# Edge stage: ranges that begin at any tile, and low features made between two one-hots

**Profile.** The page is one execution under the profiler, slowest core; times in us unless marked ns, Lnnn a source line. Parts: engine busy times, 40 slices in busy tenths (PEclk is TensorE's granted clock), DMA queues, the critical chain, the costliest instruction groups (busy, mean ns, idle before and its releaser), DMA issues. The chain is left out here.

```text
span 3353.6 us, 54508 instructions
## 1 busy us (share of the span) xinstructions
PE 2892.3 (86%) x14050; PEld 1918.6 (57%) x14051; DVE 2326.2 (69%) x5320; ACT 1457.1 (43%) x2896; POOL 79.9 (2%) x118
## 2 busy tenths in 40 slices
PE   5999999998599989778996997999976999878885
PEld 2444444444365656457775664677654777656674
DVE  5888888888222222389996345777766999679995
ACT  2444455555110001055564114666644666545553
POOL 0000000101000000000000001000000000000000
PEclk9999999999799999889997998999997999989997
DMA  2122333333333333334312533000004432143311
GB/s 72 56 79 87 105 106 105 116 114 122 131 118 110 121 110 117 99 127 126 123 57 70 166 111 67 0 0 0 0 5 156 128 121 76 55 146 119 119 48 39
DMA packets 198713, 304.22 MB, mean 91 GB/s; under 512 B 33301, under 2 KB 176068, under 8 KB 198628
## 3 DMA queue, kind: packets, MB, share of 16 engines
q1 hardware_dynamic: 186900, 256.75, 24.6%
q0 software_dynamic: 11728, 46.45, 3.8%
HBM read 255.14 MB, written 47.98 MB: 90 GB/s over the span
## 5 line engine op out<-in xcount | busy, mean ns | idle before, releaser
L1356 PE MATMUL ps<-h_att,t_p 125*125 125x257 f32 x3750 | 861.2, 388 | 97.4 <-DVE t_p L1313 78.0
L1356 PEld LDWEIGHTS ps<-h_att,t_p 125*125 125x125 f32 x3750 | 691.3, 189 | 259.5 <-DVE t_p L1313 137.4
L1210 ACT ACTIVATE t_e<-t_rrow,q 125x625 f32<-125x625 f32 x375 | 306.0, 816 | 344.5 <-DVE t_x L1301 337.4
L532 PE MATMUL ps<-marks,low_hot 125*128 125x504 f16 (+1 forms) x1638 | 320.2, 316 | 56.6 <-DVE marks L417 54.0
L478 ACT ACTIVATE r_e<-ps 125x512 f32<-125x512 f32 x273 | 163.5, 599 | 397.1 <-PE ps L521 397.1
L1313 DVE SCALAR_TENSOR_TENSOR t_p<-t_x,t_counts 125x625 f32<-125x625 f32 x375 | 302.3, 806 | 37.9 <-PE ps L1356 26.7
L1301 DVE TENSOR_TENSOR t_x<-t_e 125x625 f32<-125x625 f32 x375 | 301.4, 804 | 37.7 <-ACT t_e L1212 33.6
L749 PE MATMUL ps<-parts_a,a_ring 125*125 125x512 f16 x1250 | 282.1, 383 | 47.3 <-DMA g_bias<-in_L_gnn_b 47.3
L417 DVE TENSOR_SCALAR marks<-t_iota,begin,key 125x1050 f16<-125x1050 uint16 x546 | 300.9, 551 | 0.1
L1212 ACT ACTIVATE t_e<-t_rrow,q_slope 125x625 f32<-125x625 f32 x375 | 300.6, 802 | 0.0
L538 PE MATMUL ps<-r_e,dst_hot 125*42 125x257 f32 x1092 | 293.3, 391 | 0.0
(11 more groups left out here) (246 smaller groups left out, 4113.2 us busy)
## 6 DMA issues: line engine op xcount, KB each, us to landing
a_ring<-a_dram SPq DMA_DIRECT2D x100, 781.2 KB, 4.3
m_masks<-m_dram SPq DMA_DIRECT2D x75, 781.2 KB, 6.1
t_counts<-a_dram SPq DMA_DIRECT2D x75, 781.2 KB, 4.5
ea<-in_eaT SPq DMA_DIRECT2D x274, 125.0 KB, 2.1
a_dram<-a_out POOLq DMA_DIRECT2D x25, 781.2 KB, 3.7
m_dram<-m_out POOLq DMA_DIRECT2D x25, 781.2 KB, 4.0
gi_staged<-in_L_gnn_w SPq DMA_DIRECT2D x10, 512.0 KB, 5.6
xs<-in_x POOLq DMA_DIRECT2D x1, 3125.0 KB, 35.0
```

The costliest lines, as they stand in the source:

```text
L532: mm = pe.matmul(k.ps[:, 3 * h + m, 0:(end - c) * W], low_hot[:, i, :], marks[:, i, c * W:end * W], start=(first and i == 0 and m < 2), st ...
L1210: act.activation(e[:, m, 0, :], rrow[:, 0].rearrange("p j n -> p (j n)"), ACT.Exp, bias=k.q[:, c:c + 1])
L1356: mm = pe.matmul(k.ps[0:P, j, 0:D + 1], p[:, p_slot(c), j, :], k.h[:, c, :], start=(c == 0), stop=(c == NB - 1))
```

**Old kernel.**

| what | value |
| --- | --- |
| time, median of 3 runs | 3360.55 us |
| the profiled execution | 3355.24 us, its span 3353.6 us |
| busy, share of the span | PE 86%, VectorE (DVE) 69%, ScalarE (ACT) 43% |
| edge stage: first and last `r_e` | 34.0 us and 833.6 us of the span |
| window 300 to 500 us (of 200) | PE 184.16, DVE 166.10, ACT 100.19, granted clock 1.00 |
| one `marks`, one `low_hot` (DVE) | 551 ns, 252 ns, 546 of each |
| one low-feature operation (L395, DVE) | 417 ns, 274 of them |

**Reference program.**

```python
src = jax.random.randint(..., (50000,), 0, 3125)
dst = (3125 * jax.random.uniform(..., (50000,)) ** 2.0).astype(int32)   # then sorted, src with it
...
# layer 0, 1 and 3: sums over the edges of a destination
out = jax.ops.segment_sum(h[src] * weight[:, None], dst, n)
...
# layer 2
e = jax.nn.relu(ea @ ee_w1 + ee_b1) @ ee_w2 + ee_b2
agg = jax.ops.segment_sum(x[src] + e, dst, n)
```

**Patch.** Ranges by tile, and the place of the low features.

`stage_windows` now finds the first and the last tile that meet a sub-block, not the first and the last pair. The number of visits is half the number of tiles, rounded up, at least two, and a range is moved down where it would run past the last tile. A visit's two tiles are `tile` and `tile + 1`, with `tile` going up by two from the range's first, in a register of SyncE and one of VectorE. VectorE's order in a visit is changed: the low features were made after `dst_hot`, for the next visit; now they are made between the first and the second tile's `marks`, for the visit itself.

```diff
 # stage_windows
-        rows = k.ps[0:NS, 0, 0:4 * H].rearrange("p (s h) -> p s h", s=4)
+        rows = k.ps[0:NS, 0:2, 0:T * H].rearrange("p m (s h) -> p m s h", s=T)
...
-                dve.tensor_copy(pairs[:], pairs_i[:])
-                dve.drain()
-                dve.tensor_reduce(ext[:, 0:2], pairs[:], AX.X, ALU.min)
-                dve.tensor_reduce(ext[:, 2:4], pairs[:], AX.X, ALU.max)
+                dve.tensor_copy(tiles[:], tiles_i[:])
+                dve.drain()
+                dve.tensor_reduce(ext[:, 0], tiles[:], AX.X, ALU.min)
+                dve.tensor_reduce(ext[:, 1], tiles[:], AX.X, ALU.max)
...
-                dve.tensor_scalar(lohi[:, 0:1], lohi[:, 0:1], float(NPAIR), float(NPAIR - 2), ALU.add, ALU.min)
-                dve.drain()
-                dve.scalar_tensor_tensor(lohi[:, 1:2], lohi[:, 0:1], 2.0, lohi[:, 1:2], ALU.add, ALU.max)
-                dve.drain()
-                dve.tensor_tensor(lohi[:, 2:3], lohi[:, 1:2], lohi[:, 0:1], ALU.subtract)
+                dve.tensor_scalar(lohi[:, 0:1], lohi[:, 0:1], float(NTILE), None, ALU.add)
+                dve.drain()
+                dve.scalar_tensor_tensor(many[:], lohi[:, 1:2], 1.0, lohi[:, 0:1], ALU.add, ALU.subtract)
+                dve.drain()
+                whole(many[:], many[:], 2)
+                dve.drain()
+                dve.tensor_scalar(lohi[:, 1:2], many[:], 2.0, None, ALU.max)
+                dve.drain()
+                dve.tensor_scalar(many[:], lohi[:, 1:2], -2.0, float(NTILE), ALU.mult, ALU.add)
+                dve.drain()
+                dve.tensor_tensor(lohi[:, 0:1], lohi[:, 0:1], many[:], ALU.min)
                 dve.drain()
 # stage_edges, SyncE
+                    sp.reg_mov(tile, regs[FROM])
                     next_window(sp, regs, s + 1)
-                    with sp.Fori(lo, hi) as j:
-                        load(j)
+                    with sp.Fori(0, many) as _:
+                        t = sp.snap(done)
+                        at_tile = sp.snap(tile, min_val=0, max_val=NTILE - 2)
+                        sp.wait_ge(s_flo, t + 1)
+                        sp.wait_ge(s_fcopy, t + 1)
+                        sp.wait_ge(s_ea, t * 16 + 16)
+                        sp.dma_start(ea[:, bass.ds(t % 2, 1)].rearrange("p a e -> p (a e)"),
+                                     eaT[:, bass.ds(at_tile * P, 2 * P)]).then_inc(s_ea, 16)
+                        sp.reg_add(done, done, 1)
+                        sp.reg_add(tile, tile, 2)
 # stage_edges, VectorE
-                    def visit(j, first):
+                    def visit(first):
                         t = dve.snap(done)
-                        tile = [bass.ds(j * 2 + i, 1) for i in range(2)]
+                        n = dve.snap(first_tile, min_val=0, max_val=NTILE - 2)
+                        tile = [bass.ds(n + i, 1) for i in range(2)]
...
                         marks_of(0)
+                        low_features()
                         marks_of(1)
                         dve.wait_ge(s_acc, t + 1)
                         for i in range(2):
...
                         hot.then_inc(s_hot, 1)
                         dve.reg_add(done, done, 1)
-                        low_features()
+                        dve.reg_add(first_tile, first_tile, 2)
...
-                low_features()
                 sub_blocks(dve, body)
```

More of the change, by code:

```diff
@@ L35 @@
 KEY, FIRST_HIGH = 2600, 13
-MID, MAGIC = 62, 1.5 * 2 ** 23
+NTILE, MID, MAGIC = 2 * NPAIR, 62, 1.5 * 2 ** 23
 TAKEN = []
@@ L77, in stage_windows @@
         sb, sem = sb_of(nc, ctx), sem_of(nc, ctx)
[L78 to L82, removed]
+        H, T = NPAIR // 2, 4
+        tiles_i = sb("tiles_i", [H, T, P], I32)
+        tiles = sb("tiles", [H, T, P], F32)
+        ext = sb("ext", [H, 2, T], F32)
+        diag = sb("diag", [H, 2, T, H], F32)
         ones = sb("ones_w", [H, NS], F32)
@@ L85, in stage_windows @@
         limit = sb("limit", [NS, 2], F32)
[L86 to L90, removed]
+        tile_id = sb("tile_id", [NS, T, H], F32)
+        meets = sb("meets", [NS, T, H], F32)
+        cand = sb("cand", [NS, 2, T, H], F32)
+        lohi = sb("lohi", [NS, 2], F32)
+        many = sb("many", [NS, 1], F32)
+        lohi_i = sb("lohi_i", [NS, 2], I32)
         ids_i = sb("ids_i", [P, 2, 2 * NPAIR], I32)
@@ L100, in _ @@
             def _(sp):
-                sp.dma_start(pairs_i[:], dst.rearrange("(p a e) -> p a e", a=2, e=2 * P)).then_inc(s_in, 16)
+                sp.dma_start(tiles_i[:], dst.rearrange("(p a e) -> p a e", a=T, e=P)).then_inc(s_in, 16)
                 sp.dma_start(ids_i[:, 0], srcT).then_inc(s_ids, 16)
@@ L106, in _ @@
                 sp.wait_ge(s_out, 16)
-                sp.dma_start(k.windows[:, 0:3 * NS], k.windows_dram.rearrange("b s -> (b s)")[None, :]).then_inc(s_out, 16)
+                sp.dma_start(k.windows[:, 0:2 * NS], k.windows_dram.rearrange("b s -> (b s)")[None, :]).then_inc(s_out, 16)
                 sp.wait_ge(s_out, 32)
@@ L120, in _ @@
                           allow_small_or_imprecise_dtypes=True)
-                pool.iota(pair_id[:], pattern=[[1, 2], [2, H]], base=1, channel_multiplier=0,
+                pool.iota(tile_id[:], pattern=[[1, T], [T, H]], base=1, channel_multiplier=0,
                           allow_small_or_imprecise_dtypes=True)
@@ L145, in _ @@
                 dve.memset(ones[:], 1.0)
-                dve.memset(k.windows[:, 3 * NS:], 0)
+                dve.memset(k.windows[:, 2 * NS:], 0)
                 dve.wait_ge(s_in, 16)
-                dve.tensor_copy(pairs[:], pairs_i[:])
+                dve.tensor_copy(tiles[:], tiles_i[:])
                 dve.drain()
-                dve.tensor_reduce(ext[:, 0:2], pairs[:], AX.X, ALU.min)
-                dve.tensor_reduce(ext[:, 2:4], pairs[:], AX.X, ALU.max)
+                dve.tensor_reduce(ext[:, 0], tiles[:], AX.X, ALU.min)
+                dve.tensor_reduce(ext[:, 1], tiles[:], AX.X, ALU.max)
                 dve.wait_ge(s_tab, 1)
@@ L154, in _ @@
                 dve.drain()
-                for s in range(4):
-                    dve.tensor_scalar(diag[:, s, :], k.ident[0:H, 0:H], ext[:, s:s + 1], None, ALU.mult)
+                for m in range(2):
+                    for s in range(T):
+                        dve.tensor_scalar(diag[:, m, s, :], k.ident[0:H, 0:H], ext[:, m, s:s + 1], None, ALU.mult)
                 dve.drain().then_inc(s_diag, 1)
@@ L172, in _ @@
                 dve.wait_ge(s_row, 1)
-                dve.tensor_scalar(meets[:], rows[:, 2:4, :], limit[:, 0:1], None, ALU.is_ge)
+                dve.tensor_scalar(meets[:], rows[:, 1], limit[:, 0:1], None, ALU.is_ge)
                 dve.drain()
-                dve.scalar_tensor_tensor(meets[:], rows[:, 0:2, :], limit[:, 1:2], meets[:], ALU.is_lt, ALU.mult)
+                dve.scalar_tensor_tensor(meets[:], rows[:, 0], limit[:, 1:2], meets[:], ALU.is_lt, ALU.mult)
                 dve.drain()
-                dve.scalar_tensor_tensor(cand[:, 0], pair_id[:], float(NPAIR + 1), meets[:], ALU.subtract, ALU.mult)
-                dve.tensor_tensor(cand[:, 1], pair_id[:], meets[:], ALU.mult)
+                dve.scalar_tensor_tensor(cand[:, 0], tile_id[:], float(NTILE + 1), meets[:], ALU.subtract, ALU.mult)
+                dve.tensor_tensor(cand[:, 1], tile_id[:], meets[:], ALU.mult)
                 dve.drain()
@@ L195, in _ @@
                 pe.wait_ge(s_diag, 1)
-                for s in range(4):
-                    mm = pe.matmul(rows[:, s, :], ones[:, :], diag[:, s, :], start=(s == 0), stop=True,
-                                   skip_group_check=True)
+                for m in range(2):
+                    for s in range(T):
+                        mm = pe.matmul(rows[:, m, s, :], ones[:, :], diag[:, m, s, :], start=(s == 0), stop=True,
+                                       skip_group_check=True)
                 mm.then_inc(s_row, 1)
@@ L215, in stage_edges @@
     B_HI, B_LO = EDIM, 96
-    FROM, TO, MANY = range(3)
+    FROM, MANY = range(2)
     HALF = 12
@@ L248, in next_window @@
             for n, reg in regs.items():
-                eng.reg_load(reg, k.windows[0:1, 3 * s + n:3 * s + n + 1] if isinstance(s, int)
-                             else k.windows[0:1, bass.ds(s * 3 + n, 1)])
+                eng.reg_load(reg, k.windows[0:1, 2 * s + n:2 * s + n + 1] if isinstance(s, int)
+                             else k.windows[0:1, bass.ds(s * 2 + n, 1)])
         def window_regs(eng, name, which):
@@ L257, in window @@
         def window(eng, regs):
-            if MANY in regs:
-                return 0, eng.snap(regs[MANY], min_val=2, max_val=NPAIR)
-            return eng.snap(regs[FROM], min_val=0, max_val=NPAIR - 2), eng.snap(regs[TO], min_val=2, max_val=NPAIR)
+            return eng.snap(regs[MANY], min_val=2, max_val=NPAIR)
         def slot_of(tile, t):
@@ L269, in pairs @@
         def pairs(eng, regs, s, visit, after_first=lambda: None):
-            lo, hi = window(eng, regs)
```

(28 more changed lines are left out.)

**Predicted.** In the edge stage TensorE was taken to bound long ranges and VectorE short ones. Sum: 3360.5 - 58 (fewer visits) - 15 (VectorE's order) + 1.5 (window tables) = 3289 us, range 3262 to 3318.

**Effect.** The edit saved 2.6% of the run time.

The changed kernel takes 3273.1 us (median) against 3359.7 us for the kernel before, timed beside it: a ratio of 0.9742, 95% interval 0.9725 to 0.9758, so 86.6 us less. The predicted 3289 us was too high by 16 us; the time lies inside the range.

A forecast was written before the change was run, and what follows sets the result against it.

The forecast's parts named there:

- The count of visits: Edge stage: ranges that start at any tile save an estimated 22 of 273 visits, so 251 remain.
- general rule of a quarter visit a range: Edge stage: a range of m tiles' length takes about m/2 + 0.75 visits instead of m/2 + 1; 75 ranges save about 19.
- a correction for many short ranges: Edge stage: many short ranges are some 2.7 to 3.5 tiles long, so 22 visits saved instead of about 19.
- The price of a visit: Edge stage: each visit saved isn't its range's first and costs 2.5 to 2.78 us; 22 x 2.64 = 58 us.
- The place of the features: VectorE's order in an edge-stage visit: low features behind the first one-hot, before the second; 15 us gained over long and short ranges.
- the long ranges: Edge stage, bounded by TensorE: with the new order about 2.55 us a visit instead of 2.64, roughly 10 us in all.
- the short ranges: Edge stage, bounded by VectorE: a range falls from 6.12 to about 5.8 us; 75 x 0.2 = 15 us at best.
- the window stage: Start of the kernel, before the edge stage: the window tables cost 1 to 2 us more, 1.5 in the sum.
- The strongest way to the other side: Edge stage: late features hold up opening matmuls, 0.6 us per second visit, about 70 us; few visits saved; 3372 us; slower 0.03.

**Why the prediction was right, and which term was mis-sized.**

**The main cause.** The change took 86.6 us off, 3359.7 to 3273.1 us. They have two sources of nearly equal size, each measured by itself. With the ranges by tile alone the kernel gained 44.1 us: 19 visits fewer, 273 to 254. With the new place of the low features alone it gained 45.9 us. The second gain comes from the order of VectorE's work at the start of a range: features made one visit ahead stood in front of the evictions (the emptying of the PSUM banks of the range before) and the mask, and VectorE waited there for ScalarE (0.74 us in one range of the kernel with the ranges by tile alone) before it could evict and go on to the second visit's one-hots, for which TensorE then idled (0.72 us in that range). From the second visit to the next it took 3.54 us in the mean, and with the features in their own visit, behind the evictions, it takes 2.56 us.

**It is what stood behind the features, not the slot between the one-hots.** With the features put first in their own visit, ahead of both wide one-hots, the kernel took 3271.3 us, as fast as the changed one, and the second visit 2.76 us. Against the kernel with the ranges by tile alone (3317.4 us), this order moves only one thing ahead of the features: what VectorE does between a range's first and second visit. That is the evictions, the mask, and a pause behind them (0.38 us in the mean of the ranges without a mask) where the code loads registers. How much of the gain is the pause's no run shows. VectorE's idle time before the features was still 94.6 us there (105.6 us with the ranges by tile alone), so that idle time as a whole was not the price. By place, it fell before the features of second visits, from 0.44 to 0.15 us each, and grew before those of later visits, from 0.25 to 0.34 us, which take 2.57 us either way. The theory that the slot between the one-hots pays by filling it fell. The slot has both signs: against the features put first, steady visits of the first range take 2.55 instead of 2.60 us and second visits 2.55 instead of 2.76, but the first visits, whose successor's features stand behind a one-hot, 2.99 instead of 2.69 us (3.59 instead of 3.31 with a mask).

The Trainium skill, "PSUM — Partial Sum Buffer", section "Engine vs sequencer instructions", says that the queues of ScalarE, VectorE and GpSimd are strictly first in, first out. The trace agrees: in the kernel with the ranges by tile alone, which has the features at the end of a visit, the eviction began at 650.95, 0.03 us behind the end of the features that had waited 0.74 us.

**The count of visits.** The prediction took 22 visits away, 3 more than its own general rule of a quarter visit a range (19), by a correction for many short ranges. The count fits the rule and not the correction: 273 visits became 254. The price of a visit, 2.64 us, was close: 49.4 us over 19 visits is 2.60 us. So 58 us forecast, 49 us measured inside the edge stage.

**The place of the features: the mis-sized term.** The prediction gave it 15 us, and it measured 45.9 us. For the long ranges it had the number right (2.64 to 2.55 us forecast, 2.63 to 2.55 us measured), though it gave no working for it. It failed in the short ranges, which it let fall by 0.2 to 0.3 us as VectorE filled its idle time. It took VectorE's own work as their limit and did not follow the second visit through: there TensorE had idled for a late one-hot, and 73 such visits gave back 0.98 us each, 72 us, of which the first visits took back 31 us: some 0.55 us a range.

That the total came out within 16 us is in part luck: 9 us too many for the visits and 2 to 3 us too few for the window stage stand against 30 us too few for the place of the features.

**The strongest way to the other side was real, but smaller.** The prediction's way to a slower kernel was that the features hold up the matmuls that open a visit, by 0.6 us in each range's second visit. They do: TensorE idles 45.7 us there, 5.6 us before. It falls mostly on the visit behind a range's first (0.22 us, 0.82 us with a mask), and the gain of the second visits is more than twice as large. The 3372 us that the prediction gave for this case don't come out of its terms: 3360.5 + 70 us falls to 3372 us only if all 22 visits are saved, and it said few. With the features behind both one-hots this risk does come to pass: 3398.1 us, about 3.17 us a visit.

**The window stage.** One or two microseconds were forecast, from no row; the first relu came 4.1 us later. VectorE's passes over the table of tiles are twice as wide as those over pairs and some are new, so that the windows left for DRAM at 18.5 us instead of 14.9 us.

By the measured terms: 3359.7 - 49 - 45 + 4 = 3270 us, where 3273.1 was measured. The halves overlap by 3.4 us (90.0 against 86.6); what makes up that remainder was not taken apart.

**What to carry to other kernels.**

Work that is made one step ahead on an in-order engine carries its wait with it: whatever stands behind it, here the evictions at a range's first visit, inherits that wait. Sort the boundary steps out of the trace and time each by its place; an average over all visits (2.93 us here, 799.6 us over 273) hid that one visit of a range cost 3.5 us and all others 2.6 to 2.8. And don't price an engine's idle time by its sum: with the features first in their visit 94.6 us of it stayed while the gain was made.

**What the runs showed of the hardware.**

In the changed kernel an opening matmul begins some 0.14 us behind the end of the features that release it (123.00 + 0.42 to 123.56), and VectorE stands idle 0.20 us before the one-hot at 122.24, for the product that frees its buffer. From an opening matmul to the next visit's first one-hot it takes 1.23 us, from there to its features 0.76 us, and to the next opening matmul 0.56 us: 2.55 us a visit, a little over the 2.49 us that TensorE needed in the kernel before when its work was ready. That these steps form a loop which sets the pace is borne out by the kernel with the features behind both one-hots: the first and the last step are the same there (1.24 and 0.56 us), the middle one is 1.38 us, and a visit takes 3.17 us.
